# Four layers of attention and MLP: gammas, betas and the query scale folded into the weights, single copies of x and the output, the root on GpSimd, the row copies on ScalarE, and new instruction orders

### What is the reference?

```python
def _L0_xattn_ref(x, context, Wq, bq, Wk, bk, Wv, bv, Wo, bo, ln_gamma, ln_beta):
...
        residual = x
        xn = layer_norm(x, ln_gamma, ln_beta)
        q = xn @ bit_quant(Wq).T + bq
        k = context @ bit_quant(Wk).T + bk
        v = context @ bit_quant(Wv).T + bv
...
        scores = jnp.einsum('bqhd,bkhd->bhqk', q, k) * SCALE
        probs = jax.nn.softmax(scores, axis=-1)
        out = jnp.einsum('bhqk,bkhd->bqhd', probs, v).reshape(B, T, C)
        return residual + (out @ bit_quant(Wo).T + bo)
...
    return x
```

### What was edited?

- The gamma of a norm is multiplied into the rows of the weights behind it while those are split into high and low. For Q the factor 1/4 (HEAD_DIM ** -0.5) goes in as well, from a new tile `quart`.
- The beta of a norm goes through the unscaled weights once per sublayer (BQ, matmuls of one column; BC adds bq, bk, or b1). The value bias, with beta's part, goes through Wo into the row bias (BO, BW).
- x transposed (XT), the attention output transposed (OT) and the context (C) are copied out of PSUM once, without scale and bias, with one instruction for both halves; VectorE reads PSUM for the low part.
- Q's high part is written by ScalarE straight from PSUM (QH), its low part by VectorE from PSUM (QL). QS stays for the masked sublayers alone.
- The nine steps of 1/sqrt(var + eps) of each unit on VectorE (ten of them with the RMS norm's mean square, which stays there) become two instructions on GpSimd (RT): an add and a power of -0.5.
- The first copy of the negated maxima (NMS) moves from VectorE to ScalarE, where the second already was.
- PSUM banks of XT, OT and Q are held until the low part is made.
- The orders of all engines in both groups are new. Their texts are left out here.

```diff
@@ -85,6 +85,21 @@
     def col(self, m, p, c):
         at = COLS[self.name + p] + c
         return m["col"][:, at:at + 1]
+
+    def by_norm(self, i):
+
+        return i == 0 or (i in (1, 2) and (self.ctx_ln or not self.cross))
+
+    def gain(self, m, i, c):
+
+        at = COLS[self.name + "g"] + c
+        return (m["col"] if i else m["quart"])[:, at:at + 1]
+
+    def bias_col(self, m, p, c):
+
+        if p == "bq" or (p == "bk" and self.bias and self.by_norm(1)):
+            return m["bias"][:, self.index, ("bq", "bk").index(p), c:c + 1]
+        return self.col(m, p, c)
 
     def row(self, m, p, n):
...
@@ -263,8 +279,7 @@
 
 
 def rstd_steps(rms):
-    return (["x_stats", "x_moments", "var_eps"] + ["mean_sq"] * rms + ["half_var", "guess"]
-            + (["square_by_var", "root"] * NEWTONS)[:-1] + ["last_root"])
+    return ["x_stats", "x_moments"] + ["mean_sq"] * rms
 
 
 def wide_steps(dve, sg, name, var, tiles, out):
...
@@ -398,11 +413,14 @@
             first = m["ctx"][:, 0, 0:C * SC].rearrange("p (c s) -> p c s", c=C)
             act.activation(m["cH"][:, :, 0:SC], first, ACT.Identity).then_inc(sg["c_hi"], 1)
             act.wait_ge(*sg.at("const_in", 0))
+            act.activation(m["quart"][:, :], m["col"][:, 0:len(ATTN_NAMES) * 10], ACT.Identity, bias=0.0,
+                           scale=QK_SCALE).then_inc(sg["quart_set"], 1)
 
         @block.gpsimd
         def _(pool):
...
 ORDERS = {
...
 }
...
-READ_BY = {"BT": "o_norm", "OT": "ot_sb", "O": "x_new", "K": "k_lo", "V": "v_sb", "C": "ct_sb", "ANY": "any_sb",
-           "XT": "xt_sb", "Q": "q_sum", "NM": "nm_first nm_second", "AV": "av_sb", "H": "h_sb", "HT": "hb_sb", "Y": "x_new"}
+READ_BY = {"BT": "o_norm", "OT": "ot_lo", "O": "x_new", "BQ": "b_col", "BO": "r_set", "K": "k_lo", "V": "v_sb", "C": "ct_sb", "ANY": "any_sb",
+           "XT": "xt_lo", "Q": "q_lo", "NM": "nm_first nm_second", "AV": "av_sb", "H": "h_sb", "HT": "hb_sb", "Y": "x_new"}
...
@@ -675,21 +675,24 @@
 
     y = un.layer
     n = dict(xn=1, xt_psum=1, xt_sb=1, xt_lo=1, x_new=1, xbias=1 if y.bias else 0,
-             rstd_step=0 if next_rms is None else len(rstd_steps(next_rms)))
+             rstd_step=0 if next_rms is None else len(rstd_steps(next_rms)), var_eps=0 if next_rms is None else 1,
+             rstd=0 if next_rms is None else 1)
...
@@ -831,10 +833,13 @@
 
                     if k:
                         sp.wait_ge(*sg.after("fw_lo", un, 2))
+                        sp.wait_ge(*sg.after("b_psum", un))
                     elif un.before(B).layer.ffn:
                         sp.wait_ge(*sg.after("fw_lo", un.before(B)))
                     else:
                         sp.wait_ge(*sg.after("w_lo", un.before(B)))
+                        if un.before(B).layer.bias:
+                            sp.wait_ge(*sg.after("r_psum", Unit(group, un.g - un.n - B)))
                     if y.ffn:
                         which = ("w1", "w2")[k]
...
@@ -885,7 +890,16 @@
         def _(pool):
             for st, k, un in order_of(group, "pool"):
                 y, prev = un.layer, un.back(1)
-                if st == "VC":
+                if st == "RT":
+
+                    cols = slice(un.n, un.n + 1)
+                    pool.wait_ge(*sg.after("rstd_step", un))
+                    var = m["root"][:, 0, cols] if next_rms[un.g // B] else m["mv"][:, cols, 1]
+                    pool.tensor_scalar(m["root"][:, 1, cols], var, EPS, 1.0, ALU.add, ALU.mult).then_inc(sg["var_eps"], 1)
+                    pool.wait_ge(*sg.after("var_eps", un))
+                    pool.tensor_tensor(m["rs"][:, cols], m["root"][:, 1, cols], m["power"][:, :], ALU.pow)\
+                        .then_inc(sg["rstd"], 1)
+                elif st == "VC":
 
                     pool.memset(vA[:, :, :, :, HD + 1:32], 0.0).then_inc(sg["v_const"], 1)
                     pool.memset(vA[:, :, :, :, HD:HD + 1], 1.0).then_inc(sg["v_const"], 1)
...
@@ -903,6 +917,8 @@
                     if y.bias:
 
                         pool.wait_ge(*sg.after("xn", un))
+                        if not y.ffn:
+                            pool.wait_ge(*sg.after("r_set", Unit(group, un.g - un.n)))
                         pool.tensor_tensor(x[:, un.n, :], x[:, un.n, :], y.row(m, "b2" if y.ffn else "bo", S), ALU.add)\
                             .then_inc(sg["xbias"], 1)
                     if y.in_mask:
@@ -923,7 +939,8 @@
                     if prev:
                         act.wait_ge(*sg.after("h_psum" if which == "w1" else "y_psum", prev))
                     staged, hi, _ = wide_weight(which, half)
-                    act.activation(hi, staged, ACT.Identity).then_inc(sg["fw_hi"], 1)
+                    act.activation(hi, staged, ACT.Identity, bias=0.0,
+                                   scale=y.col(m, "g", half) if which == "w1" else 1.0).then_inc(sg["fw_hi"], 1)
                 elif st == "HS":
 
                     act.wait_ge(*sg.after("h_psum", un, C * (k + 1)))
...
@@ -946,34 +963,46 @@
                     if prev:
                         act.wait_ge(*sg.after(("k_psum", "v_psum", "q_psum", "o_psum")[k], prev))
                     i = W_ORDER[k]
-                    act.activation(wh[:, i, :, :], m["w"][:, i, :, :], ACT.Identity).then_inc(sg["w_hi"], 1)
+                    if y.by_norm(i):
+                        for c in range(C):
+                            ins = act.activation(wh[:, i, c, :], m["w"][:, i, c, :], ACT.Identity, bias=0.0,
+                                                 scale=y.gain(m, i, c))
+                    else:
+                        ins = act.activation(wh[:, i, :, :], m["w"][:, i, :, :], ACT.Identity)
+                    ins.then_inc(sg["w_hi"], 1)
                 elif st == "XT":
                     act.wait_ge(*sg.after("xt_psum", un))
                     last_x_used(act, un)
                     if un.before(1):
                         act.wait_ge(*sg.after("xt_lo", un.before(1)))
-                    for dst in (xT, xH):
-                        for c in range(C):
-                            ins = act.activation(dst[:, c, :], PS[:, BANK[st, k, un.g], c * S:(c + 1) * S],
-                                                 ACT.Identity, bias=0.0 if y.rms else y.col(m, "b", c),
-                                                 scale=y.col(m, "g", c))
-                    ins.then_inc(sg["xt_sb"], 1)
+                    act.activation(xH[:, :, :], PS[:, BANK[st, k, un.g], 0:C * S].rearrange("p (c s) -> p c s", c=C),
+                                   ACT.Identity).then_inc(sg["xt_sb"], 1)
+                elif st == "QH":
+
+                    act.wait_ge(*sg.after("q_psum", un))
+                    act.wait_ge(*sg.after("b_col", Unit(group, un.g - un.n)))
+                    if prev:
+                        act.wait_ge(*sg.after(f"q_kept{prev.par}", prev))
+                    for c in range(C):
+                        ins = act.activation(qHL[:, 0, c, :], PS[:, BANK["Q", 0, un.g], c * S:(c + 1) * S],
+                                             ACT.Identity, bias=y.bias_col(m, "bq", c))
+                    ins.then_inc(sg["q_hi"], 1)
                 elif st == "C":
                     act.wait_ge(*sg.after("ct_psum", un, k + 1))
                     if prev and k == 0:
                         act.wait_ge(*sg.after("c_lo", prev))
-                    for c in range(C):
-                        ins = act.activation(cxT[:, c, k * y.KS:(k + 1) * y.KS],
-                                             PS[:, BANK[st, k, un.g], c * y.KS:(c + 1) * y.KS], ACT.Identity,
-                                             bias=y.col(m, "b", c), scale=y.col(m, "g", c))
-                    ins.then_inc(sg["ct_sb"], 1)
+                    act.activation(cxT[:, :, k * y.KS:(k + 1) * y.KS],
+                                   PS[:, BANK[st, k, un.g], 0:C * y.KS].rearrange("p (c s) -> p c s", c=C),
+                                   ACT.Identity).then_inc(sg["ct_sb"], 1)
                 elif st == "K":
                     act.wait_ge(*sg.after("k_psum", un, k + 1))
                     if prev:
                         act.wait_ge(*sg.after(f"k_kept{prev.par}", prev))
+                    if y.bias:
+                        act.wait_ge(*sg.after("b_col", Unit(group, un.g - un.n)))
                     for n, c in enumerate((k,) if y.cross else range(C)):
                         ins = act.activation(kHL[:, 0, c, 0:y.KP], PS[:, BANK[st, k, un.g], n * S:n * S + y.KP],
-                                             ACT.Identity, bias=y.col(m, "bk", c) if y.bias else 0.0)
+                                             ACT.Identity, bias=y.bias_col(m, "bk", c) if y.bias else 0.0)
                     ins.then_inc(sg["k_sb"], 1)
                 elif st == "V":
                     act.wait_ge(*sg.after("v_psum", un, k + 1))
...
@@ -986,11 +1015,8 @@
                     act.wait_ge(*sg.after("ot_psum", un))
                     if prev:
```

(187 more changed lines are left out.)

305 lines of the change are left out of this document (127 added, 178 removed).

### Where does the old version spend its time?

How to read it: one execution, slowest core, us unless ns; L and a number is a source line. 1 busy time by engine, 2 the same in 40 slices (tenths; PEclk the granted TensorE clock), 3 DMA queues, 4 the chain that set the end, 5 groups by cost and what they waited for, 6 DMA issues and landing times. The chain is left out here.

```text
span 866.2 us, 15895 instructions; the slowest of 8 cores (849.9 to 866.2 us)
## 1 busy us (share of the span) xinstructions
PE 712.8 (82%) x5746; PEld 622.2 (72%) x5746; DVE 541.9 (63%) x1571; ACT 433.8 (50%) x935; POOL 83.7 (10%) x82
## 2 busy tenths in 40 slices
PE   0549889887889849999999995787889898698786
PEld 0547678776777639998999994666668877576575
DVE  5636667565778576655557436566758547586673
ACT  3324547342455446555554444564675356365673
POOL 4420100012120000000000002200001002110010
PEclk9967979666999869999999998799989769897899
DMA  5686643348765023333442103987201536866300
GB/s 162 209 159 151 141 76 82 99 88 175 167 156 128 14 65 118 115 99 116 115 115 98 50 1 93 214 177 171 49 2 58 120 84 133 162 122 155 74 2 22
DMA packets 87149, 93.89 MB, mean 108 GB/s; under 512 B 56488, under 2 KB 81440, under 8 KB 83616
## 3 DMA queue, kind: packets, MB, share of 16 engines
q1 hardware_dynamic: 86096, 91.87, 44.8%
q10 hardware_dynamic: 976, 1.00, 0.4%
HBM read 72.50 MB, written 20.35 MB: 107 GB/s over the span
## 5 line engine op out<-in xcount | busy, mean ns | idle before, releaser
L1305 PE MATMUL psum<-kS,qS 128*112 128x376 f32 (+1 forms) x384 | 125.7, 400 | 54.7 <-DMA qS<-q_scratch 32.4
L1305 PEld LDWEIGHTS psum<-kS,qS 128*112 128x112 f32 x384 | 68.7, 211 | 80.3 <-DMA qS<-q_scratch 34.5
L1331 PE MATMUL psum<-qS,kS 128*125 128x224 f32 (+1 forms) x448 | 96.1, 317 | 9.5 <-DVE qS L1120 3.8
L1331 PEld LDWEIGHTS psum<-qS,kS 128*125 128x125 f32 (+1 forms) x448 | 76.2, 203 | 26.2 <-DVE qS L1120 8.5
L1104 DVE TENSOR_REDUCE L2mx<-psum 112x1 f32<-112x375 f32 x128 | 66.2, 542 | 39.9 <-PE psum L1305 38.4
L181 PE MATMUL psum<-MOEw2H,MOEhH 128*112 128x256 f32 x288 | 81.2, 282 | 3.8 <-DVE x_all L1567 3.8
L181 PE MATMUL psum<-MOEw2L,MOEhH 128*112 128x256 f32 x288 | 80.9, 281 | 0.0
L181 PE MATMUL psum<-MOEw2H,MOEhL 128*112 128x256 f32 x288 | 80.8, 281 | 0.0
L1000 ACT ACTIVATE L2P<-psum 125x448 f32<-125x448 f32 (+1 forms) x112 | 57.0, 544 | 35.5 <-PE psum L1331 23.4
L1471 ACT ACTIVATE MOEhf<-psum 128x448 f32<-128x448 f32 x72 | 39.9, 554 | 68.9 <-PE psum L181 65.0
L1000 ACT ACTIVATE L0P<-psum 125x448 f32<-125x448 f32 (+1 forms) x112 | 57.0, 545 | 28.1 <-PE psum L1337 20.2
(11 more groups left out here) (266 smaller groups left out, 1857.1 us busy)
## 6 DMA issues: line engine op xcount, KB each, us to landing
kS<-k_scratch SPq DMA_DIRECT2D x32, 376.0 KB, 7.3
w1f<-ffn_w_dram SPq DMA_DIRECT2D x9, 1024.0 KB, 8.4
w2f<-ffn_w_dram SPq DMA_DIRECT2D x9, 1024.0 KB, 5.4
qS<-q_scratch SPq DMA_DIRECT2D x48, 168.0 KB, 3.5
k_scratch<-L0kHL SPq DMA_DIRECT2D x32, 188.0 KB
kS<-k_scratch SPq DMA_DIRECT2D x32, 188.0 KB, 8.2
k_scratch<-L2kHL SPq DMA_DIRECT2D x32, 188.0 KB
attn_w<-attn_w_dram SPq DMA_DIRECT2D x5, 1024.0 KB, 5.2
```

The costliest lines, as they stand in the source:

```text
L1305: ins = pe.matmul(PS[0:S, 2 + k % 2, n * y.KP:(n + 1) * y.KP], qS[:, un.par, h // 2, h % 2, :], kS[:, un.par, h // 2, 0:y.KP], start=n == ...
L1331: ins = pe.matmul(PS[0:y.KS, k % 2, 2 * S * n:2 * S * (n + 1)], kS[:, un.par, j, kt * y.KS:(kt + 1) * y.KS], qS[:, un.par, j, :, :], start ...
```

### How fast was the old version?

| | us |
|---|---|
| median of 3 runs | 871.35 |
| the three runs | 867.67, 871.35, 898.58 |
| the profiled execution | 867.95 |
| its span, slowest core (core 3) | 866.2 |
| spans of the other cores | 849.9 to 863.1 |

### What happened to the run time?

The edit saved 2.4% of the run time.

| | before | after |
|---|---|---|
| median, us | 869.51 | 847.99 |
| all runs, us | 866.68 to 898.58 | 847.83 to 851.85 |
| ratio, 95% interval | | 0.9762 (0.9723 to 0.98) |
| spans of the cores in the profiled execution, us | 849.9 to 866.2 | 835.1 to 846.1 |

The change makes the kernel 2.4% faster. In some executions of any of these kernels the cores of one half of the chip show a lower granted clock and the time is some per cent longer, as in the 898.58 us above; the ratios here leave such executions out, the medians and ranges do not.

What follows compares the result with a forecast made beforehand. TensorE was taken to bound the kernel loosely where the change acts, held back by VectorE's in-order list. 871 - 30 (idle time back) + 6 (bias products and serial copies) = 847 us, range 826 to 867 us.

Steps and rivals of the forecast that it cites:

- 30 us of TensorE's idle time: In the two groups around the experts: 30 us of TensorE's 102.5 us matmul idle time come back through fewer late steps.
- the granted clock: Over the whole kernel: stays as it is, at 0.80 and 0.88, adding nothing to the forecast sum.
- VectorE's list holds back what TensorE waits for: Around the experts: VectorE's in-order list is long enough to delay splits, negated maxima and norms that TensorE needs.
- The rival: Ahead of the transposed scores: serial maxima copies on ScalarE, up to 26 us; with GpSimd queues about 880 us; slower chance 0.08.
- The 102.5 us of idle time: TensorE's matmul idle time left in the two groups around the experts, busy 176.8 of 215 and 301.7 of 366 us.
- VectorE's relief: In both stretches around the experts: 85 to 95 us less VectorE work, a quarter of its 369 us.
- The bias products: On TensorE: small added products for the biases, estimated at 5 to 8 us in all.
- The loss: 6 us paid for the bias products and the serial copies, added back to the forecast time.

### Why was the prediction right, and where its steps were not?

The prediction gave 847 us (826 to 867): 30 us of TensorE's idle time come back from a lighter VectorE, 6 us are paid for bias products and serial copies, and the granted clock stays as it is. Measured were 847.99 us, 0.9762 of the kernel before (0.9723 to 0.98).

**Main cause.** The gain comes from work taken out of VectorE's in-order list, together with orders written for the shorter list; neither makes it alone. With the old operations under the new orders the kernel took 887.85 us (1.0211 of before), and with the new operations under the old orders 918.99 us (1.0547), in both with the steps that had no place in these lists put in by rule. Under the new orders the change of operations is thus worth 4.5 points of the ratio, some 39 us, that placement included. Two parts carry about half of it: with the first copy of the negated maxima put back on VectorE the kernel took 858.04 us, about 10 us more, and with the nine root steps put back on it 861.92 us, 11 to 14 us more; both were placed by the same rule. Whether the two add up, and what the remainder is, was not tested. The single copies of x and of the output are no large part: with ScalarE making four copies of each again two runs took 848.45 and 852.2 us, against 847.83 to 851.85 us of the kernel after.

**How the load acted.** The prediction said that VectorE's list holds back what TensorE waits for, not that VectorE is full. The traces bear it out. VectorE is busy 63% of the span before and 56% after. TensorE's matmuls waited 75.3 us for VectorE before and 40.4 us after (mean of the cores); of this some 15 us only changed their name, as the wait at the very start was for the first norm before (15.0 us) and is put down to TensorE's own sequencer after (13.5 us). Their waits for DMA grew from 32.3 to 44.0 us. With the copy of the maxima on VectorE, TensorE waited 13.2 us for it under the new orders, and 3.1 us when ScalarE makes both copies in a row. With the root on VectorE, TensorE waited 5.7 us for norms of the second group, 8.7 us before the change, and there is no such wait after it. By the Trainium skill, page "TensorE: Matmul & The Clock Gate", section "Architectural detail: the array is 16× 32×32, not 1× 128×128", the queues of ScalarE and VectorE are strict FIFO. The trace agrees: with the bias products left out and the read of the queries issued earlier, a reduction whose scores were ready at about 547 us started at 552.13 us, behind a step that waited 9.37 us for ScalarE.

**The idle time and the clock.** On the slowest core TensorE's matmuls idled 153.4 us of the span before and 138.1 us after: 15.3 us came back, half of the predicted 30. The other 4.8 us of the 20.1 us that the span lost are busy time (712.8 to 708.0 us), and that although the bias products are in it: with them left out the matmuls were busy 695.4 us, idled 152.8 us, and the kernel was no faster. So the matmuls that both kernels have took less time, by 2.4% in the sum of their groups (mean of the cores), and the mean granted clock was 0.903 instead of 0.889. The prediction put this term at nothing. No run holds the clock still, so it stays open how much of the gain is the clock's, and whether the change of work raised it; the old operations under the new orders had 0.890 and the new ones under the old orders 0.875, both slower kernels.

**The rival.** It said that two copies of 536 ns in a row on ScalarE, 48 times, add up to 26 us ahead of the transposed scores. Under the new orders they did not: TensorE waited 2.2 + 0.9 us for them in all, and putting one back on VectorE made the kernel slower. The copies did get serial (525 and 536 ns); what one of them replaced was a copy of 607 ns on VectorE. Under the old orders the rival was partly at work: TensorE waited 12.8 us for these copies with all new operations, and with that one copy alone moved it waited 7.4 us, where before it was 4.9 us for both, and the kernel took 871.56 us, no gain. GpSimd's root did not hold up much: 586 ns of power, and 2.9 + 0.6 us of VectorE's waits.

**Terms that were mis-sized.**

- The 102.5 us of idle time were counted from 45 to 260 and from 500 to 866 us. The experts stand at 315.3 to 521.9 us of that core, so the count leaves out 55 us of the first group and takes in 22 us of the experts; at the true marks the two groups have 113.9 us of idle time before and 99.1 us after.
- VectorE's relief was put at 85 to 95 us and was 65.6 us of busy time (541.9 to 476.3). The groups by line add up to 601.2 us before and 523.1 us after, 78.1 us less: the records of neighbours overlap, by 59.3 us in all before and 46.8 us after, so that rows do not add up to busy time. The low part of Q also became two instructions of 328 ns.
- The bias products were put at 5 to 8 us of TensorE. They are 128 matmuls of one column whose weight loads take a median of 192 ns, 24.6 us, and without them the matmuls are busy 12.6 us less. Their price was near zero all the same: without them the kernel took 849.96 us. They are larger than predicted and cost less: without them TensorE idles 14.7 us more. The Trainium skill, page "TensorE: Matmul & The Clock Gate", section "LDWEIGHTS (loading the stationary operand)", says that a weight load's time goes by the columns of the stationary operand, about 107 ns for 128 by its formula. The trace agrees that one moving column does not make the load cheap; the 107 ns it does not bear out, and the measured 192 ns for f32 are what counts here.
- The loss was put on bias products and serial copies, 6 us. What was given back lies elsewhere: 9.0 us between the experts' end and the first maximum of the next group (35.4 to 44.4 us in the mean of the cores), and 3.0 us in the experts, which stays open. Most of the 9.0 us are the new orders': with the old operations they make it 41.9 us. There TensorE's own list, the trip of the stacked queries through DRAM and the buffer of the keys limit side by side. With the bias products left out TensorE waited 8.3 us for the queries on core 0 and the stretch took 43.3 us; with the read of the queries issued earlier it took 44.0 us; with both, 42.1 us, VectorE then standing behind ScalarE, which waited 9.2 us for a write of keys.

**What the sum owed to luck.** The number came out within 1 us, and its terms did not. The idle time that came back was half of the 30 us, the bias products cost nothing, and a term that was left out, shorter matmuls at a higher granted clock, made up the difference. Nor do the runs split the gain into a part of the operations and a part of the orders: taken in one sequence the orders cost 2.1% and the operations then bring 4.5 points, in the other the operations cost 5.5% and the orders then bring 7.9 points. The prediction did not separate them either.

### What carries over to other kernels?

Where every engine runs a written list, the value of moving an instruction is known only with a list made for it: moving one copy alone changed nothing (1.0026), and the same copy was worth about 10 us in the new lists. Write down what happens to the granted clock as a term of its own: here the matmuls' busy time fell by 4.8 us although new ones worth 12.6 us were in it. Look for the copy or short chain that TensorE waits for behind long reductions, and move that, even onto an engine that then does two in a row. When one suspect is removed and a stretch does not move, remove two together and read which wait ends last, before calling either innocent.

### What did the runs show of the hardware that was not expected?

- A ScalarE copy out of PSUM of 128x112 f32 took 266 to 297 ns plain and, in the second group, 441 to 450 ns with a scale and a bias per partition (356 to 370 ns with a bias per partition alone, the copies of the output before).
- GpSimd made a power of 112x1 in 586 ns, and the add ahead of it in 222 to 298 ns, together about half of the 1.8 us that nine root steps add up to on VectorE (rows of 149 to 234 ns each), and off its list.
- TensorE's one-column f32 products with 128x128 weights cost 192 ns of weight load each, about what a full product's load costs (203 ns in the mean for the stacked scores, 128x112).
